# Layers one and three of a four-layer cross-attention kernel: two heads at a time in row halves, with the operand split moved to GpSimd

## The diff under test

L0 and L2 are done by a new function, `pair_layer`; `layer1` and L3 stay. In it a head's 48 stacked rows, its mask and its maxima lie in rows 0 to 50 of one half of the 128 rows, the next head's in rows 64 to 114, and two matmuls at row positions 0 and 64 make the scores of two heads, into the two banks of one double bank. S and E share a ring of three double banks; one reduction on DVE and one exponential on ACT serve both heads, so a batch has 32 units where it had 64. Projections have one bank, G, and ACT copies each once into an SBUF tile, `whole`, from which GpSimd makes both parts; before, ACT made the high part and DVE the low one out of PSUM. The parts are written to DRAM three times, in the order of the stack. The O rows go through DRAM and come back with the 16 rows of each head side by side; GpSimd multiplies them there by the reciprocals of the sums (`join`), and in L0 adds the residual. The output projection of L0 contracts two tiles of 128 rows, before four. In L2 the sum of the exponentials is a 33rd column of V, and GpSimd does most of the arithmetic behind the moments.

```diff
--- before.py
+++ after.py
+def pair_layer(nc, io, kind, src, dst):
...
+    l2 = kind == "l2"
...
+    ROWS = K_MAX + 2
+    SCALE = 1.0 / float(np.sqrt(D))
+    RING = 3
+    NP = 5 if l2 else 6
+    OG = 8 if l2 else 4
...
+    PIECES = [((1,), "m1", 0), ((2, 4), "q0", 2), ((6, 8), "k0", 2), ((10, 12), "q1", 2), ((14, 16), "k1", 2), ((18,), "m0", 1),
+              ((20, 21), "v0", 1), ((23, 24), "v1", 1)]
+    if not l2:
+        PIECES += [((26, 27), "y0", -1), ((29, 30), "y1", -1)]
+    FIRST = ["q0", "k0", "q1", "k1"]
+    TILE = {"q0": 0, "q1": 1, "k0": 2, "k1": 3}
+    RANK = {"q0": 0, "k0": 1, "q1": 2, "k1": 3}
+    DUP = {"q": ((0, "hi"), (1, "hi"), (2, "lo")), "k": ((0, "hi"), (2, "hi"), (1, "lo"))}
...
+    def s_unit(u):
+        return u // 4, u % 4
+    def e_unit(u):
+        if l2:
+            return u // 4, u % 4
+        g, ch, i = u // 8, u % 8 // 2, u % 2
+        return 2 * g + i, ch
...
+        whole = sb("whole", [P, 2, 512])
...
+        qs = [sb(f"qs{i}", [P, HP, NT], F32R) for i in range(2)]
+        ks = [sb(f"ks{i}", [P, HP, NT], F32R) for i in range(2)]
...
+        pT = sb("pT", [P, NP, 2, NT])
+        oT = [sb(f"oT{i}", [P, OG, NT]) for i in range(2)]
...
+            att = sb("att", [P, 2, NT])
+        ring = [c.enter_context(nc.psum_tensor(f"{kind}_R{i}", [P, 2, 512], F32)) for i in range(RING)]
...
+        x_loaded, ctx_loaded, stacked = ([sem(f"{n}{i}") for i in range(2)] for n in ("x_loaded", "ctx_loaded", "stacked"))
...
+        def ring_wait(eng, what, b, u):
+            i = ring_at[what, b, u]
+            if i >= RING:
+                before, pb, pu = pair_uses[i - RING]
+                eng.wait_ge(maxed if before == "S" else expd, UNITS * pb + pu + 1)
+            return ring[i % RING]
...
+            def part(what, b):
+                if exists(b):
+                    j, t, i = TILE[what], "qk".index(what[0]), int(what[1])
+                    sp.wait_ge(lo_put, 4 * b + RANK[what] + 1)
+                    for blk, of in DUP[what[0]]:
+                        d = parts[b % 2, t, i, blk].rearrange("d h n -> (d h) n")
+                        sp.dma_start(d, (hi if of == "hi" else lo)[:, j, :].bitcast(F32)).then_inc(written[j], 16)
+            def stack(b, half):
+                if exists(b):
+                    if b < 2:
+                        sp.wait_ge(inited[b], 2 if l2 else 1)
+                    else:
+                        sp.wait_ge(scored2, UNITS * (b - 2) + 16 * (half + 1))
+                    d = b % 2
+                    hp = slice(4 * half, 4 * half + 4)
+                    if l2:
+                        m = mask_scr[1].rearrange("b (o u n) -> b o u n", o=1, u=1)[b].to_broadcast([1, 4, NT])
+                        for s in range(2):
+                            sp.dma_start(ks[d][64 * s + STACK:64 * s + STACK + 1, hp, :].bitcast(F32), m).then_inc(stacked[half], 16)
+                    for t, into, j in ((0, qs, half), (1, ks, 2 + half)):
+                        sp.wait_ge(written[j], 48 * (b + 1))
+                        for s in range(2):
+                            view = parts[d, t, half].rearrange("b d (r s) n -> s (b d) r n", s=2)[s]
+                            sp.dma_start(into[d][64 * s:64 * s + STACK, hp, :].bitcast(F32), view).then_inc(stacked[half], 16)
...
+            def maxima_out(b, half):
+                if exists(b):
+                    sp.wait_ge(mlo_put[half], b + 1)
+                    for k, buf in enumerate((max_hi, max_lo)):
+                        sp.dma_start(max_scr[k, 8 * half:8 * half + 8].rearrange("h (t n) -> (h t) n", n=P),
+                                     buf[:, half, :].bitcast(F32)).then_inc(max_written[half], 16)
+            def maxima_in(b, half):
+                if exists(b):
+                    sp.wait_ge(max_written[half], 32 * (b + 1))
+                    for s in range(2):
+                        view = max_scr[:, 8 * half:8 * half + 8].rearrange("k (r s) n -> s k r n", s=2)[s]
+                        sp.dma_start(qs[b % 2][64 * s + K_MAX:64 * s + ROWS, 4 * half:4 * half + 4, :].bitcast(F32), view).then_inc(max_in[half], 16)
+            def o_rows_out(b, half):
+                if exists(b):
+                    sp.wait_ge(o_moved, OG * b + OG // 2 * (half + 1))
+                    ge(sp, att_in, 64 * b)
+                    if l2:
+                        for s in range(2):
+                            sp.dma_start(o_scr[:, 4 * half:4 * half + 4, s, :], oT[b % 2][64 * s:64 * s + 32, 4 * half:4 * half + 4, :]).then_inc(o_out, 16)
+                    else:
+                        for g in (2 * half, 2 * half + 1):
+                            sp.dma_start(o_scr[:, g, :], oT[b % 2][:, g, :]).then_inc(o_out, 16)
...
+                        sp.dma_start(compact[:, 0, :], sum_scr.rearrange("h n -> (h n)").rearrange("(p f) -> p f", p=P)).then_inc(compact_in, 16)
+                    else:
+                        sp.wait_ge(o_out, 16 * O_OUTS * (b + 1))
+                        view = o_scr.rearrange("(j e) g n -> e j (g n)", e=32)[D].rearrange("j (c f) -> j c f", f=HEADS * NT // P)
+                        sp.dma_start(compact[:, 0, :], view).then_inc(compact_in, 16)
...
+                if exists(b):
+                    if l2:
+                        sp.wait_ge(o_out, 16 * O_OUTS * (b + 1))
+                        ge(sp, y_put, b)
+                        for t in range(2):
+                            for w in range(2):
+                                view = o_scr.rearrange("(w d) r s n -> w (r s) d n", w=2)[w, 8 * t:8 * t + 8]
...
+            def reciprocals(b):
+                if exists(b):
+                    sp.wait_ge(inverted, b + 1)
+                    ge(sp, rinv_in, 16 * RINVS * b)
+                    sp.dma_start(rec_scr.rearrange("h n -> (h n)").rearrange("(p f) -> p f", p=P), compact[:, 1, :]).then_inc(rec_out, 16)
+                    sp.wait_ge(rec_out, 16 * (b + 1))
+                    ge(sp, normed, 2 * b if l2 else b)
+                    if l2:
+                        for t in range(2):
+                            view = rec_scr[8 * t:8 * t + 8].unsqueeze(1).to_broadcast([8, D, NT])
+                            sp.dma_start(rinv[:, t, :], view).then_inc(rinv_in, 16)
+                    else:
+                        for g in range(4):
+                            view = rec_scr.rearrange("(j g) n -> g j n", g=4)[g].unsqueeze(0).to_broadcast([D, 4, NT])
+                            sp.dma_start(rinv[64 * (g % 2):64 * (g % 2) + 64, g // 2, :], view).then_inc(rinv_in, 16)
...
+            for n in range(-1, BATCHES + 1):
+                stack(n + 1, 1)
+                if not l2:
+                    finish(n - 2)
+                    residual(n - 1)
+                o_rows_out(n - 1, 1)
+                maxima_out(n, 1)
+                sums_in(n - 1)
+                maxima_in(n, 1)
+                if not l2:
+                    rows_in(n - 1)
+                part("q0", n + 2)
+                if l2:
+                    rows_in(n - 1)
+                reciprocals(n - 1)
+                load_x(n + 3)
+                part("k0", n + 2)
+                part("q1", n + 2)
+                stack(n + 2, 0)
+                part("k1", n + 2)
+                maxima_out(n + 1, 0)
+                o_rows_out(n, 0)
+                maxima_in(n + 1, 0)
+                load_ctx(n + 3)
+                if l2:
+                    finish(n - 1)
+                    residual(n)
...
+            def score(b, u):
+                if u % 16 == 0:
+                    pe.wait_ge(stacked[u // 16], 16 * STACKS * (b + 1))
+                hp, qt = s_unit(u)
+                bank = ring_wait(pe, "S", b, u)
+                for s in range(2):
+                    r = slice(64 * s, 64 * s + K_MAX)
+                    mm = pe.matmul(bank[:, s, :], qs[b % 2][r, hp, qt * P:(qt + 1) * P], ks[b % 2][r, hp, :], start=True, stop=True,
+                                   tile_position=(64 * s, 0))
+                mm.then_inc(scored1, 1)
+            def score_turned(b, u):
+                if u % 16 == 0:
+                    pe.wait_ge(max_in[u // 16], 32 * (b + 1))
+                hp, ch = e_unit(u)
+                bank = ring_wait(pe, "E", b, u)
+                for s in range(2):
+                    r = slice(64 * s, 64 * s + ROWS)
+                    mm = pe.matmul(bank[:, s, :], ks[b % 2][r, hp, ch * P:(ch + 1) * P], qs[b % 2][r, hp, :], start=True, stop=True,
+                                   tile_position=(64 * s, 0))
+                mm.then_inc(scored2, 1)
+            def weigh_four(b, t):
+                g, ch = t // CH, t % CH
+                k = UNITS * b + 2 * t
+                pe.wait_ge(expd, k + 2)
+                if t == 0:
+                    pe.wait_ge(v_put, 2 * (b + 1))
+                    if b == 0:
+                        pe.wait_ge(ones_set, 2 if l2 else 1)
+                if ch == 0:
+                    ge(pe, o_moved, OG * b + g)
```

(120 more changed lines are left out.)

327 lines of the change are left out of this document (added).

## The computation

```python
# L0: query x and context are (8, 256, 512) = (batch, channel, position)
q = conv1x1(Wq, query).reshape(B_, H, D, Lq)                  # H = 16, D = 16, Lq = 512
k = conv1x1(Wk, context).reshape(B_, H, D, Lq)
v = conv1x1(Wv, context).reshape(B_, H, D, Lq)
attn = softmax(einsum('bhdi,bhdj->bhij', q, k) * D ** -0.5, axis=-1)
out = einsum('bhij,bhdj->bhdi', attn, v).reshape(B_, Cq, Lq)
x = conv1x1(Wo, out) + bo[None, :, None] + query
...
# L2: the same scores, with biases on q, k, v and a key mask; then
mean = einsum('bhqk,bhkd->bhqd', attn, v)
ex2 = einsum('bhqk,bhkd->bhqd', attn, v * v)
std = sqrt(relu(ex2 - mean * mean))                           # and transposed back to (batch, channel, position)
xn = masked_instance_norm(x, mask)
out = (xn * std + mean) * mask
```

## Where the time went without the edit

| | whole span | 120 to 600 us (L0) | 3400 to 3950 us (L2) |
|---|---|---|---|
| length, us | 4601.9 | 480 | 550 |
| PE busy | 89% | 96% | 94% |
| DVE busy | 53% | 63% | 65% |
| ACT busy | 36% | 57% | 56% |
| GpSimd busy | 13% | 6% | 6% |
| granted PE clock (1 is full speed) | | 0.98 | 0.98 |
| mean DMA share, GB/s | 77 GB/s | 0.57, 117 | 0.59, 126 |

### Profiler output for the unedited kernel

One profiled execution on the slowest core, in us unless ns is written; L12 is line 12 of the kernel. 1 busy time (PEld: TensorE's weight loads), 2 busy tenths in 40 slices (PEclk: granted clock), 3 DMA queues, 4 the chain that ended last, 5 costly groups with the idle time before them and its releaser, 6 DMA issues. The chain is left out here.

```text
span 4601.9 us, 66509 instructions
## 1 busy us (share of the span) xinstructions
PE 4109.4 (89%) x20896; PEld 2911.4 (63%) x20896; DVE 2423.0 (53%) x5377; ACT 1648.7 (36%) x3517; POOL 618.7 (13%) x304
## 2 busy tenths in 40 slices
PE   6999968999899997969999899979699989938997
PEld 3444426888788885858888788868444444316664
DVE  6665616555555555455555555563366666423331
ACT  1555543333332223223232333332035555523332
POOL 2000002111121112211111211122200000010000
PEclk8999988999999998989999899989779999969998
DMA  7555622110110101021110111011345665546663
GB/s 139 110 124 112 127 66 87 41 35 27 44 38 25 41 25 48 28 95 42 41 41 5 60 41 41 25 39 37 92 82 119 140 131 123 118 130 141 159 162 98
DMA packets 260736, 354.57 MB, mean 77 GB/s; under 512 B 36052, under 2 KB 145780, under 8 KB 259912
## 3 DMA queue, kind: packets, MB, share of 16 engines
q1 hardware_dynamic: 220200, 295.20, 27.5%
q10 hardware_dynamic: 40320, 56.64, 3.6%
HBM read 267.26 MB, written 84.46 MB: 76 GB/s over the span
## 5 line engine op out<-in xcount | busy, mean ns | idle before, releaser
L702 DVE TENSOR_REDUCE l_nmax<-l_S 128x1 f32<-128x512 f32 (+1 forms) x1152 | 757.5, 686 | 638.7 <-PE l_S L477 631.5
L562 ACT ACTIVATE l_pT<-l_E 128x512 f32<-128x512 f32 x1152 | 642.3, 596 | 664.1 <-PE l_E L487 597.3
L477 PE MATMUL l_S<-l_ks,l_qs 96*128 96x512 f32 (+2 forms) x1280 | 635.4, 519 | 121.8 <-DMA l_ks<-l_parts 68.2
L1186 ACT ACTIVATE l_probs<-l_S,l_nmax 128x257 f32<-128x257 f32 x512 | 244.4, 477 | 1066.3 <-DVE l_nmax L1293 1066.3
L477 PEld LDWEIGHTS l_S<-l_ks,l_qs 97*128 97x128 f32 (+1 forms) x1280 | 248.8, 199 | 472.4 <-DVE l_nmax L702 290.7
L487 PE MATMUL l_E<-l_qs,l_ks 99*128 99x512 f32 (+1 forms) x1280 | 472.8, 391 | 30.4 <-ACT l_pT L562 27.6
L750 POOL TENSOR_TENSOR l_oT<-l_oT,l_rinv 128x512 f32<-128x512 f32 (+1 forms) x96 | 105.0, 1094 | 1780.1 <-DMA l_rinv<-l_sums_by_head 1780.1
L1293 DVE TENSOR_REDUCE l_nmax<-l_S 128x1 f32<-128x257 f32 x512 | 214.6, 419 | 244.6 <-PE l_S L1116 241.5
L487 PEld LDWEIGHTS l_E<-l_qs,l_ks 99*128 99x128 f32 x1280 | 235.1, 193 | 156.1 <-issue 125.3
L457 PE MATMUL l_O<-l_pT,l_vb 128*32 128x512 f32 (+1 forms) x2560 | 320.6, 573 | 9.9 <-ACT l_oT L576 7.6
L1116 PE MATMUL l_S<-l_k,l_q 128*128 128x257 f32 x1024 | 306.0, 380 | 3.7 <-DVE l_q L1275 3.7
(11 more groups left out here) (179 smaller groups left out, 7959.9 us busy)
## 6 DMA issues: line engine op xcount, KB each, us to landing
l_parts<-l_hi ACTq DMA_DIRECT2D x108, 256.0 KB, 2.5
l_parts<-l_lo ACTq DMA_DIRECT2D x108, 256.0 KB, 3.2
l_qs<-l_parts SPq DMA_DIRECT2D x204, 128.0 KB
l_ks<-l_parts SPq DMA_DIRECT2D x204, 128.0 KB
l_rinv<-l_sums_by_head SPq DMA_DIRECT2D x256, 64.0 KB, 2.1
l_raw_wk<-in_L_xattn_wk_dram SPq DMA_DIRECT2D x32, 512.0 KB, 6.1
l_raw_wv<-in_L_xattn_wv_dram SPq DMA_DIRECT2D x32, 512.0 KB, 7.0
l_raw_wq<-in_L_xattn_wq_dram SPq DMA_DIRECT2D x32, 512.0 KB, 4.5
```

The lines of the kernel that those rows point to most:

```text
L477: mm = pe.matmul(S[k % 2][:, w * NT:(w + 1) * NT], qs[d][0:K_MAX, h, qt * P:(qt + 1) * P], ks[d][0:K_MAX, h // SLOTS, :], start=True, stop ...
L562: act.activation(pT[:, t % RU, W * i:W * i + W, :], E[k % 2][:, :].rearrange("p (w n) -> p w n", n=NT), ACT.Exp, scale=SCALE).then_inc(exp ...
L702: dve.tensor_reduce(nmax[:, half, col:col + W], S[k % 2][:, :].rearrange("p (w n) -> p w n", n=NT), AX.X, ALU.max, negate=True)\
L1186: act.activation(probs[:, s % 4, :], S[s % 2][:, 0:KEYS], ACT.Exp, bias=nmax[:, s % 4:s % 4 + 1], accum_out=rsum[:, s % 4:s % 4 + 1]).then ...
```

## A guess before measuring

The prediction took TensorE to bound both layers, with DMA about level in L0 after the change. From 4605 us it took 16 x 15 us for batches and 15 us at the ends: 4350 us, between 4240 and 4500.

## On the chip

The kernel now needs 5.9% less time.

The changed kernel takes 4331.3 us (4323.3 to 4334.4, 4 runs) against 4606.5 us before (4 runs): a ratio of 0.9409, 95% interval 0.9389 to 0.9429, or 275 us less. The profiled execution has a span of 4321.5 us, 280 us less than the profiled one before. Runs more than 1.5% above the fastest of the same kernel count as slow and are not compared; that concerns two of the four runs of the first experiment.

A forecast was written before the change was run, and what follows sets the result against it.

The forecast's parts named there:

- TensorE sets the pace in both layers: L0 and L2: TensorE bounds batches of 72.5 us (308 instructions, busy 96%) and 83.7 us (420 instructions).
- Row halves overlap as the column strips do; scores fall from 30 to 15 us a batch: S and E matmuls: two heads in the row halves run at once, so 30 us a batch become 15.
- TensorE is left with 51 us a batch of L0: TensorE in L0: after score matmuls lose 15 us and the output projection 4 us, 51 us a batch remain.
- Not all of this will be kept: Batches: DMA traffic and the reciprocal chain's join eat part of the gain, leaving 57 us in L0 and 68 in L2.
- 51 us of full DMA a batch: DMAs in L0: bytes grow from about 8.5 to 10.5 MB a batch, making 51 us, level with TensorE.
- a late join on GpSimd: GpSimd: the reciprocal chain ends in a join that stands between the splits; no size of its own given.
- 15 us less in each of 16 batches: Both layers: each batch 15 us shorter, at 57 and 68 us, 16 x 15 us in all.
- about 66 us: L2 batch: keeps its 34 us of O work and drops by 15 us to about 66 us.
- A little at the ends, 15 us: Outside the 16 batches, at the ends: 15 us less.
- The strongest way to a slower kernel: Row halves do not overlap and the late join delays splits and ScalarE: 5 us more a batch, 4685 us; slower given 0.10.
- the batch term: The 16 batches of both layers: 15 us less each, 240 us forecast in all.
- the end term: The ends, outside the batches: 15 us less forecast.

The follow-up runs named there:

- the first experiment: Changed kernel with both heads of each S and E pair read from the same half of the rows: 4639.2 to 4769.5 us, median 4704.9, ratio 1.0217 to the kernel before.

## Afterwards

### Why the prediction came out near: the mechanism held, four terms were off and cancelled in part

4350 us was predicted and 4331.3 us measured, 255 us less against 275 us less. The main cause is the one that was forecast: the score matmuls of two heads run side by side in the two halves of TensorE's rows. With both kinds of score matmuls put one behind the other, a batch at a granted clock of 1.00 took 72 us instead of 60.9 in L0 and 82.1 instead of 69.2 in L2, where the kernel before took 69.2 and 83.8. So the overlap is worth 11 and 13 us a batch, 8 x (11 + 13), or about 190 us of the 275, and without it next to nothing is won in the batches. The matmuls' own time is more, 1024 pairs at 0.23 us or 236 us (a pair takes 0.34 us to the next matmul, 0.57 in one half), but part of it takes the place of waits: without the overlap TensorE waited for reductions 2.7 us in 160 us of L0, with it 28.1 us in 330. The whole kernel without the overlap took 4639.2 us in its fastest run, 308 more than the changed one, but a lower clock has a share in that. With only the pairs of transposed scores put back it took 4458.4 us, 127 more; there a batch at clock 1.00 was 4.8 and 6.1 us longer, and in L0 the clock had a share again.

Step by step:

- **"TensorE sets the pace in both layers"**: right. It was busy 96% and 94% there before, and it still is 90% and 97% (296.4 of 330 us, 434.4 of 450 us). The batches were counted at 308 and 420 instructions and have 306 and 418, which changes 72.5 and 83.7 us by less than 1%.
- **"Row halves overlap as the column strips do; scores fall from 30 to 15 us a batch"**: right in kind and in size. The claim was carried over from four O matmuls that take 0.133 us each, and nothing in the kernel before showed it for row halves; it held. A pair's second matmul costs nothing visible (0.34 us for a pair against 0.57 us with both in one half). The Trainium skill says of row tiling what was assumed, on the page "TensorE: Matmul & The Clock Gate", section "Part 3: Packing small matmuls — row/col tiling": matmuls at different row positions run concurrently. The trace agrees, with these 0.34 us.
- **"TensorE is left with 51 us a batch of L0"**: this term was too small, by about 6 us. Going from E over one full-array float32 product of 512 columns and S to the next E took 1.34 us with one head and takes 1.72 us with two, so a full-array product amid row-half pairs costs 0.38 us more than amid full-array score matmuls. There are 16 such pieces in a batch of L0 (q, k, v and y) and 12 in L2, 6 and 5 us. The Trainium skill has the likely reason, on "TensorEngine Tiling (Array Packing)", section "Key Properties": "Changing tiling mode (not just tile) drains the TensorE". The trace shows the 0.38 us; no run here varied the number of changes, so the reason is argued and not shown.
- **"Not all of this will be kept"**: right for L0, which came to 62.1 us where 57 were forecast, but mostly not for the reasons given. The forecast put it on DMAs, 51 us of full DMA a batch, and on a late join on GpSimd. Bytes grew as said (167 GB/s x 62.1 us = 10.4 MB a batch), but the DMA share hardly moved, 0.57 to 0.61, and DMA time of a batch even fell from 0.57 x 72.5 = 41 to 0.61 x 62.1 = 38 us. To scale the old share by the new bytes was the faulty step. Stack reads go in pieces of 384 KB where they were 128 KB, which may be why; no run varied that alone. GpSimd did wait for the reciprocals (78 us in 330 us), but TensorE never waited for GpSimd. What TensorE waited for was the reduction one unit earlier, 28 us in 5.3 batches or 5 us a batch, 51 + 6 + 5 = 62 us. The forecast had bounded VectorE's reductions (44 us a batch, measured 32 x 1.22 = 39) but not this wait. A quarter of it, 7.2 us, does come from the chain of the reciprocals, by a way that the forecast did not have: VectorE stands before them until a DMA has brought the sums, and the next reduction is late. With reductions of half the length the kernel took 4305.2 us, 26 us less, so that this wait is a real term, though a small one; 4.6 and 4.3 us of that lie in the heads of the two layers and 2 us in each batch of L0.
- **"15 us less in each of 16 batches"**: measured 10.9 us in L0 and 15.7 us in L2, 213 us in all where 240 were forecast. (For L2 the forecast also gave "about 66 us"; 83.7 less 15 is 68.7, and its total used 68.) L2 has the same overlap, fewer full-array pieces and next to no wait for reductions (1.3 us in 450 us), because its O work fills every unit instead of every other.
- **"A little at the ends, 15 us"**: this was the term that was missed most. The heads of the two layers are 64 us shorter: L0 reaches its first exponential after 69.8 us instead of 96.3, L2 after 77.1 instead of 114.5. About 16 and 22 us of that lie between the first score matmul and the first exponential, where TensorE now waits less for the second half of the stacked rows (10.8 us instead of 20.2 in L0, 11.1 instead of 21.2 in L2) and for reductions (4.5 instead of 10.3, 3.8 instead of 7.8); the rest is an earlier first score matmul. With the split put back on ScalarE and VectorE the heads grew by 10 us each, so some 20 of the 64 us are the split's; what the rest is due to, no run separates.
- **"The strongest way to a slower kernel": no overlap, and a late join that holds up the splits, 4685 us**: neither came. With the overlap taken away, the two fastest runs took 4639.2 and 4682.8 us, partly by a lower clock that the forecast did not have.

So the batch term was 27 us too high and the end term 52 us too low (64 us at the heads and 3 at the end of L2 against 15), 255 - 27 + 52 = 280 us in the two layers' traces, which is what the profiled executions differ by; the medians differ by 275 us. That the forecast came within 20 us is in part luck: these two misses have opposite signs.

The other two parts of the change are side matters. With the split back on ScalarE and VectorE the kernel took 4353.9 us, 23 us more, most of it in the heads; with reductions and exponentials of one head at a time 4350.4 us, 19 us more. That VectorE and ScalarE had idle time in the same stretches before (37% and 43% in L0) foretold this.

### What to carry to other kernels

Where TensorE sets the pace and a contraction fits in 64 of the 128 rows (at most 51 here), put two of them in the row halves: the second is free here (0.34 us for a pair as for one), and this alone paid about 190 of 275 us, while wider evacuations and a moved split paid about 20 us each. Count what stands between the packed matmuls: each full-array product amid pairs cost 0.38 us more than amid full-array matmuls. Where an engine works in a fixed order, look for the DMA that it waits for between two steps of the critical path: a wait for the reciprocals' input delayed the reduction behind it and then TensorE, by 1.2 to 2.2 us in most batches of L0. And do not scale a DMA share by bytes when the transfers change shape.

### What the hardware showed that was not expected

With all score matmuls, S and E, in one half of the rows TensorE was as busy as ever (80 of 80 us from 280 to 360 us), and yet its granted clock stood at 0.52 there, and at 0.65 from 120 to 200 us, where the kernel before had 0.96 to 1.00 in stretches of that length from 120 to 550 us at 93 to 97% busy. Just before, from 200 to 280 us, it was 0.97 at 96% busy. With the E pairs alone in one half the clock also fell in L0, to 0.50 from 80 to 120 us, 0.61 from 120 to 160 us and 0.58 from 520 to 560 us at 98% busy, but it was 1.00 from 160 to 520 us. The four runs of the kernel with both in one half spread over 130 us (4639.2 to 4769.5), those of the other changed kernels over 7 to 14 us. Of the 316 us that its profiled execution took more than the changed kernel's, about 190 are longer batches at full clock, by the prices above; the rest falls in the main where the clock was low (0.60 to 0.62 in three of L0's batches, of 92 to 108 us each). Why it fell is open.
